# Causal attention with masked products replaced: Sigmoid shifted by 20, diagonal blocks zeroed by GpSimd and VectorE

## The diff under test

The mask product and its `maskb` are gone, and each head's `shifted` is two products instead of four, with one more row of the contraction (113): it adds 20 for every query. ScalarE takes Sigmoid of the negated value instead of Exp. The blocks in `PTS` are in another order. Then, in step `p + 8`, GpSimd zeroes what the mask hid of both diagonal blocks of the pair's first head, and VectorE multiplies those of the second by a triangle of ones and zeros; `pv` waits for both. `DEEP` is 20.0, `K_KEEP` is the place of the triangle (`np.triu` of ones) among the constants, and `cut0` and `cut1` are new semaphores.

```diff
@@ -55,12 +59,13 @@
 K_MASK = K_ID + P
 K_ROT = K_MASK + 2 * P
 K_HALF = K_ROT + 4 * NT
-NK = K_HALF + 1
-
-
-
-
-LAG_ST, LAG_PV, LAG_M = 7, 10, 5
+K_KEEP = K_HALF + 1
+NK = K_KEEP + P
+
+
+
+
+LAG_ST, LAG_CUT, LAG_PV, LAG_M = 7, 8, 10, 5
 STEPS = NP + LAG_PV - 1
 R_PTS = 10
...
@@ -238,6 +242,10 @@
             r = rden[:, :, :].rearrange("p a (k o) -> p a k o", o=1).broadcast_to((P, 2, T // 32, D))
             return eng.tensor_tensor(OPK[:, :].rearrange("p (k a d) -> p a k d", a=2, d=D), by_block(OTT[:, :, :])[:, :, :, 0:D], r, ALU.mult)
+
+        def diagonals(h):
+
+            return PTS[:, h % R_PTS, :].rearrange("p (k q) -> p k q", q=P)[:, 0:3:2, :]
         def max_slots(r):
             return MP[:, r, :, 0:2 * OCT].rearrange("p t (k h) -> p t k h", k=2)
...
@@ -362,6 +370,12 @@
                 pool.wait_ge(S["ln_var"], n * NT + t + 1)
                 nc.gpsimd.tensor_tensor(mv[:, t, 3:4], mv[:, t, 2:3], K[:, K_HALF:K_HALF + 1], ALU.pow).then_inc(S["ln_rstd"], 1)
+            def cut_first(p):
+
+                pool.wait_ge(S["pr"], 2 * p + 1)
+                own = diagonals(2 * p)
+                nc.gpsimd.affine_select(own, own, [[0, 2], [1, P]], ALU.is_ge, zero, base=0, channel_multiplier=-1).then_inc(S["cut0"], 1)
+
             def normalise(o):
                 pool.wait_ge(S["rd"], o + 1)
                 wait(pool, "on", o)
...
@@ -372,6 +386,7 @@
                 pool.wait_ge(S["oh"], o + 1)
                 nc.gpsimd.tensor_tensor(OL[:, c, :], ON[:, c, :], OH[:, c, :].bitcast(F32), ALU.subtract).then_inc(S["ol"], 1)
+            zero = nc.gpsimd.to_reg(0.0)
             rest(0, 0, 0)
             rest(0, 0, 1)
             third_piece(0, 0, 0)
...
@@ -381,6 +396,8 @@
                 third_piece(0, 0, m)
             for g in range(STEPS):
                 b, s = divmod(g, PAIRS)
+                if LAG_CUT <= g < NP + LAG_CUT:
+                    cut_first(g - LAG_CUT)
                 if b < B:
                     for m in HALF1_STEPS[b > 0].get(s, []):
                         rest(b, 1, m)
...
@@ -488,7 +505,7 @@
                 wait(act, "pv", (2 * p - R_PTS) // 4 + 1)
                 act.wait_ge(S["stt"], 2 * p + half + 1)
-                nc.scalar.activation(PTS[:, (2 * p + half) % R_PTS, :], st_pair[:, half, 0:SW], ACT.Exp, scale=-1.0).then_inc(S["pr"], 1)
+                nc.scalar.activation(PTS[:, (2 * p + half) % R_PTS, :], st_pair[:, half, 0:SW], ACT.Sigmoid, scale=-1.0).then_inc(S["pr"], 1)
             def chan_hi(o):
                 n, c = divmod(o, OCTS)
...
@@ -542,9 +559,7 @@
             w_hi(4)
             w_hi(5)
             act.wait_ge(S["k_in"], 16)
-            for name, dst, at in (("ident", identb, K_ID), ("mask", maskb, K_MASK + P)):
-                twice = K[:, at:at + P].rearrange("p (o k) -> p o k", o=1).broadcast_to((P, NT, P))
-                nc.scalar.activation(dst[:, :, :], twice, ACT.Copy).then_inc(S[name], 1)
+            nc.scalar.activation(identb[:, :], ident, ACT.Copy).then_inc(S["ident"], 1)
             sine(0, 0, DENSE[0][3])
             w_hi(6)
             first_piece(0, 0, 0)
...
@@ -700,6 +715,13 @@
                                                               op0=ALU.add, op1=ALU.min, accum_out=nb[:, g % 2, t, u + half:u + half + 1])
                     last.then_inc(S["mx"], 1)
+            def cut_second(p):
+
+                dve.wait_ge(S["pr"], 2 * p + 2)
+                own = diagonals(2 * p + 1)
+                keep = K[:, K_KEEP:K_KEEP + P].rearrange("p (o k) -> p o k", o=1).broadcast_to((P, NT, P))
+                nc.vector.tensor_tensor(own, own, keep, ALU.mult).then_inc(S["cut1"], 1)
+
             def max_pieces(g):
                 dve.wait_ge(S["mx"], OCT * g + OCT)
...
@@ -773,8 +795,9 @@
             dve.wait_ge(S["pads"], 1)
             own = QS[:, 1, :, :].rearrange("p t (o h k) -> p t o h k", h=OCT, k=P)
             for h in range(OCT):
-                last = nc.vector.memset(own[:, :, :, h, SROWS + h:SROWS + h + OCT + 1:OCT], 1.0)
-            last.then_inc(S["pads"], 1)
+                nc.vector.memset(own[:, :, :, h, SROWS + h:SROWS + h + OCT + 1:OCT], 1.0)
+            nc.vector.memset(strips[:, 0:NT, :, MROWS:MROWS + 1], DEEP)
+            nc.vector.memset(strips[:, NT:2 * NT, :, MROWS:MROWS + 1], 1.0).then_inc(S["pads"], 1)
             nc.vector.memset(MP[:, :, :, :], 0.0).then_inc(S["pads"], 1)
             for c in range(NC):
...
@@ -803,6 +826,8 @@
                     maximum(g)
                     if g % 4 == 3:
                         max_pieces(g // 4)
+                if LAG_CUT <= g < NP + LAG_CUT:
+                    cut_second(g - LAG_CUT)
                 if b > 1 and s in (1, 3):
                     layernorm(b - 2, s // 2)
                 if g >= LAG_PV + 4 and (g - LAG_PV) % 4 == 0:
...
@@ -1007,26 +1032,25 @@
                     pe.wait_ge(S[f"mq{g % 2}"], 16 * (g // 2 + 1))
                 for half in range(2):
                     wait(pe, "pr", 2 * p + half - 1)
-                    q = QT[g % OCTS][0:MROWS, 0, (2 * j + half) % OCT, :]
-                    k = QT[g % OCTS][0:MROWS, 1, (2 * j + half) % OCT, :]
+                    q = QT[g % OCTS][0:MROWS + 1, 0, (2 * j + half) % OCT, :]
+                    k = QT[g % OCTS][0:MROWS + 1, 1, (2 * j + half) % OCT, :]
                     to = st_pair[:, half, :]
-                    nc.tensor.matmul(to[:, 0:T], maskb[:, 0, :], identb[:, :, :], start=True, stop=False)
-                    nc.tensor.matmul(to[:, P:T], k[:, P:T], q[:, P:T], start=False, stop=False)
-                    nc.tensor.matmul(to[:, 0:P], k[:, 0:P], q[:, 0:P], start=False, stop=True)
-                    nc.tensor.matmul(to[:, T:SW], k[:, 0:P], q[:, P:T], start=True, stop=True).then_inc(S["stt"], 1)
+                    nc.tensor.matmul(to[:, 0:T], k[:, 0:P], q[:, 0:T], start=True, stop=True)
+                    nc.tensor.matmul(to[:, T:SW], k[:, P:T], q[:, P:T], start=True, stop=True).then_inc(S["stt"], 1)
             def pv(q):
                 b, g = divmod(q, H // 4)
                 wait(pe, "tt", q)
                 wait(pe, "mt_c", min((2 * q + LAG_PV - LAG_M) // 4 + 1, NO))
-                pe.wait_ge(S["pr"], 4 * q + 4)
+                pe.wait_ge(S["cut0"], 2 * q + 2)
+                pe.wait_ge(S["cut1"], 2 * q + 2)
                 if g == 0:
                     pe.wait_ge(S["v_sb"], b * NT + NT)
-                for key, to, blocks in ((0, slice(0, T), slice(0, 3, 2)), (1, slice(P, T), slice(1, 2))):
+                for key, to, at in ((0, slice(0, T), slice(0, T)), (1, slice(P, T), slice(T, SW))):
                     for r in range(4):
-                        probs = PTS[:, (4 * q + r) % R_PTS, :].rearrange("p (k q) -> p k q", q=P)[:, blocks, :]
+                        probs = PTS[:, (4 * q + r) % R_PTS, at]
                         last = nc.tensor.matmul(bAV[32 * r:32 * r + 32, to], V[:, b % 2, key, 4 * g + r, :], probs,
                                                 start=(key == 0), stop=(key == 1))
                 last.then_inc(S["pv"], 1)
```

More of the change, by code:

```diff
@@ L26 @@
 HUGE = 3.0e38
+DEEP = 20.0
 SLOT = 8 * D
@@ L169, in layer @@
         nb = sb("nb", [P, 2, NT, OCT], F32, ph1)
-        identb = sb("identb", [P, NT, P], BF16, ph1)
-        maskb = sb("maskb", [P, NT, P], BF16, ph1)
+        identb = sb("identb", [P, P], BF16, ph1)
         rden = sb("rden", [P, 2, T // 32], F32, ph1)
@@ L215, in layer @@
         names = """w_in0 w_in1 w_in2 w_in3 w_in4 w_in5 w_in6 w_in7 w_in8 w_in9 k_in x_in0 x_in1 x_in2 x_in3 xh0 xl0 xl1 xt_in0 xt_in1 xn_in gu_in0 gu_in1 wd_in0 wd_in1
-                   ident mask pads v_init w_hi w_lo xh xl
-                   proj vals t1 rope hi rest mid lo v_sb stk00 stk01 stk02 stk03 stk10 stk11 stk12 stk13 stk20 stk21 stk22 stk23 stk30 stk31 stk32 stk33 sc mx mp0 mp mt_t mt_c mq0 mq1 stt pr pv tt rd pk on oh ol yp
+                   ident pads v_init w_hi w_lo xh xl
+                   proj vals t1 rope hi rest mid lo v_sb stk00 stk01 stk02 stk03 stk10 stk11 stk12 stk13 stk20 stk21 stk22 stk23 stk30 stk31 stk32 stk33 sc mx mp0 mp mt_t mt_c mq0 mq1 stt pr cut0 cut1 pv tt rd pk on oh ol yp
                    res ln_dve ln_var ln_rstd y_out yt yh yl
@@ L982, in maxima @@
                 for t in range(NT):
-                    last = nc.tensor.matmul(bAV[0:MCOLS, T + t * P:T + (t + 1) * P], MP[:, g % 2, t, :], identb[:, 0, :], start=True, stop=True)
+                    last = nc.tensor.matmul(bAV[0:MCOLS, T + t * P:T + (t + 1) * P], MP[:, g % 2, t, :], identb[:, :], start=True, stop=True)
                 last.then_inc(S["mt_t"], 1)
@@ L1060, in _ @@
             pe.wait_ge(S["ident"], 1)
-            pe.wait_ge(S["mask"], 1)
             for at in (2, 3):
@@ L1170 @@
     k[:, K_HALF] = -0.5
+    k[:, K_KEEP:K_KEEP + P] = np.triu(np.ones((P, P)))
     nc = bacc.Bacc("TRN2", target_bir_lowering=False, num_devices=1)
```

## The program it belongs to

```python
scores = jnp.einsum('bqhd,bkhd->bhqk', xq, xk) * scale
causal = jnp.tril(jnp.ones((T, T), dtype=bool))
scores = jnp.where(causal[None, None], scores, NEG_INF)
probs = jax.nn.softmax(scores.astype(jnp.float32), axis=-1).astype(xq.dtype)
out = jnp.einsum('bhqk,bkhd->bqhd', probs, xv).reshape(B, T, C)
```

## Where the time went without the edit

| | before |
|---|---|
| three runs, us | 382.21, 383.49, 383.57 (median 383.49) |
| span of the profiled execution, us | 380.6 |
| mean granted TensorE clock | 0.981 |
| TensorE busy, us | 358.7 (94%) |
| VectorE busy, us | 251.5 (66%) |
| ScalarE busy, us | 205.4 (54%) |
| GpSimd busy, us | 124.6 (33%) |
| chain that ended last, by engine | PE 72%, ACT 8%, DMA 7%, POOL 4% |

### Its profile

The page is one execution under the profiler, slowest core; times in us unless marked ns, Lnnn a source line. Parts: engine busy times, 40 slices in busy tenths (PEclk is TensorE's granted clock), DMA queues, the critical chain, the costliest instruction groups (busy, mean ns, idle before and its releaser), DMA issues.

```text
span 380.6 us, 7299 instructions
## 1 busy us (share of the span) xinstructions
PE 358.7 (94%) x2474; PEld 276.6 (73%) x2474; DVE 251.5 (66%) x895; ACT 205.4 (54%) x387; POOL 124.6 (33%) x143
## 2 busy tenths in 40 slices
PE   7998698899999999997999999999999999999992
PEld 5785375677777666775777778888888888878882
DVE  5828677577668867779437458777555655467776
ACT  5975377684856767497543562464434433322221
POOL 4153126260544525383331201344332223111111
PEclk9998799999999999999999999999999999999997
DMA  7959927659291876939900400114112211001111
GB/s 261 364 92 212 171 42 106 130 93 193 53 166 32 129 159 106 197 75 184 231 26 0 146 29 0 28 52 143 43 40 83 83 28 29 0 0 57 56 55 55
DMA packets 79985, 37.59 MB, mean 99 GB/s; under 512 B 68688, under 2 KB 73168, under 8 KB 79952
## 3 DMA queue, kind: packets, MB, share of 16 engines
q1 hardware_dynamic: 77072, 35.08, 41.0%
q10 hardware_dynamic: 2880, 2.10, 2.8%
HBM read 17.24 MB, written 2.10 MB: 51 GB/s over the span
## 4 chain that ended last, share of the span: by engine, by line
PE 72%; ACT 8%; DMA 7%; POOL 4%; issue 3%; DVE 3%; SPq 2%; ACTq 0%; POOLq 0%; DVEq 0%
PE bank L906 7%; PE bank L908 6%; PE bank L907 6%; PE bank L1030 5%; PE st_pair L906 5%; PE st_pair L908 5%; PE st_pair L907 5%; DMA QT<-QS 5%; PE s_pair L906 5%; PE s_pair L908 5%; PE s_pair L907 5%; PE st_pair L1013 3%; PE bank L1135 3%; PE bank L1136 3%; DMA w_raw<-wqkvo 2%
## 5 line engine op out<-in xcount | busy, mean ns | idle before, releaser
L491 ACT ACTIVATE PTS<-st_pair 128x384 f32<-128x384 f32 x128 | 57.5, 490 | 34.0 <-PE st_pair L1016 29.0
L699 DVE CUSTOM_DVE_ANT_0 SM<-s_pair,K 128x128 bf16<-128x128 f32 (+1 forms) x172 | 52.5, 352 | 22.4 <-PE s_pair L998 22.1
L352 POOL TENSOR_TENSOR RQ<-RQ,QS 128x256 f32<-128x256 f32 x32 | 23.0, 718 | 78.0 <-ACT QS L468 77.8
L337 POOL TENSOR_TENSOR GL<-gu_raw,GH 128x1024 fp32r<-128x1024 f32 x11 | 27.0, 2452 | 65.1 <-ACT GH L531 65.1
L621 ACT ACTIVATE f_a<-f_c 128x512 f32<-128x512 f32 x22 | 13.9, 632 | 55.8 <-DVE f_c L831 55.8
L699 DVE CUSTOM_DVE_ANT_0 SM<-bank,K 128x128 bf16<-128x128 f32 x84 | 26.6, 354 | 19.1 <-PE bank L998 19.1
L1013 PE MATMUL st_pair<-identb,maskb 128*128 128x256 bf16 x128 | 35.5, 277 | 3.5 <-DMA QT<-MT 1.8
L906 PE MATMUL st_pair<-YH,GH 128*128 128x512 f32 x80 | 31.2, 390 | 0.0
L907 PE MATMUL st_pair<-YL,GH 128*128 128x512 f32 x80 | 31.1, 389 | 0.0
L908 PE MATMUL st_pair<-YH,GL 128*128 128x512 f32 x80 | 31.1, 389 | 0.0
L906 PE MATMUL s_pair<-YH,GH 128*128 128x512 f32 x76 | 29.9, 393 | 0.0
(11 more groups left out here) (150 smaller groups left out, 973.4 us busy)
## 6 DMA issues: line engine op xcount, KB each, us to landing
gu_raw<-wgu SPq DMA_DIRECT2D x11, 512.0 KB, 4.2
w_raw<-wqkvo SPq DMA_DIRECT2D x6, 512.0 KB, 9.5
wd_raw<-wd SPq DMA_DIRECT2D x11, 256.0 KB, 2.9
RES<-x SPq DMA_DIRECT2D x4, 512.0 KB, 4.0
out<-o SPq DMA_DIRECT2D x7, 256.0 KB, 2.0
XR<-xT SPq DMA_DIRECT2D x3, 512.0 KB, 5.2
w_raw<-wqkvo ACTq DMA_DIRECT2D x4, 256.0 KB, 4.7
QT<-QS SPq DMA_TRANSPOSE x64, 3.4
```

The source lines that it names most:

```text
L491: nc.scalar.activation(PTS[:, (2 * p + half) % R_PTS, :], st_pair[:, half, 0:SW], ACT.Exp, scale=-1.0).then_inc(S["pr"], 1)
L699: last = nc.vector.tensor_tensor_reduce(out=SM[:, (2 * p + half) % 3, cols], in0=bS[(2 * p + half) % 3][:, cols], in1=above, scale=1.0, sc ...
```

## Expected

The prediction took TensorE to bound the kernel between about 60 and 220 us. Of 15 us gross it gave back 7, leaving minus 8: 375.5 us, range 369 to 383.

## Timing with the edit

The kernel now needs 0.9% less time.

The changed kernel takes 380.0 us (median of 6 runs, 378.44 to 380.11) where the kernel before takes 383.4 us: the ratio is 0.991, with a 95% interval of 0.989 to 0.9935. It is 3.4 us faster. Forecast were 8, and 380.0 lies in the range of 369 to 383.

A forecast was written before the change was run, and what follows sets the result against it.

The forecast's parts named there:

- The gross gain: TensorE's stream: dropping the mask product saves 0.12 us a head, over 128 heads 15 us gross.
- VectorE's cut, taken as 0.35 us: VectorE: 64 added products of 128x256 at about 0.35 us each, from 686 ns for 128x512, 22 us in all.
- VectorE and TensorE level at 2.5 us a pair: Stretch from 140 to 180 us: both engines need 2.5 us a pair, so some gain goes back; 7 us allowed overall.
- jitter: Between the level VectorE and TensorE, 140 to 180 us: unevenness that takes back some of the gain.
- GpSimd's cuts would delay the splits a little: At each change of batch: 64 GpSimd selections delay the splits ahead of the transposes a little; no separate size.
- the bound of 718: GpSimd: each of 64 selections takes at most near the 718 ns of its two-input 128x256 operation.
- `pv` has slack for cuts made one step earlier: The second product waits for cuts made one step before it, with some slack; no size given.
- From 180 us on the whole gain counts: From 180 us on TensorE is full and VectorE half idle, so nothing of the gain is lost there.
- The way to the other side: VectorE's cut costs 0.7 us beside GpSimd, VectorE paces at 2.85 us a pair: about 390 us; chance of slower 0.10.

## Afterwards

### Why the prediction was right in direction and wrong in size

**The main cause.** The change made the kernel 3.4 us faster: the work that it takes from TensorE is worth 9.1 us and not 15 (measured with both cuts left out: 374.0 us against 383.1), and the cuts give 5.7 us back. The largest part of those 5.7 that the runs single out is VectorE's product of two SBUF operands, which stands still while GpSimd runs an operation that reads SBUF: with a transpose of the same size in its place, one SBUF operand and 440 ns at the median, the kernel took 375.7 us, 4.0 us less than with the product when each is set against the kernel before; at most 1.6 of these may be a higher granted clock. So the stalls cost 2.4 to 4.0 us.

**The gross gain, 15 us for 0.12 us a head over 128 heads, is the step that failed: it measured 9.1.** The 0.12 us is right where TensorE is the pace. A head's products went from 0.29 to 0.16 us between starts, and where the mask product was run twice, steps 16 to 36 of the pipeline (20 pairs of heads) took 4.2 us longer, and without mask and cuts 4.0 us less, against 4.8 expected. But the prediction multiplied it by all heads, from the busy share of TensorE. From step 36 to 60 the kernel without mask and cuts saved 1.0 us where 5.8 were expected, and at most 1.6 of what is missing there is its clock. TensorE's busy share was 37 to 40 of each 40 us from 60 us on, also where the chain ran over other engines: in the kernel before it passes from 121.9 to 134.6 us over ScalarE, GpSimd and a transpose DMA of 5.4 us, ahead of the scores of step 40. The end of it, from the chain of the kernel before (start, duration):

```profile
126.58 0.67 POOL RQ L352
...
129.19 5.36 DMA QT<-QS
...
134.80 0.22 PE bank L997
```

Steps 36 to 40 took 10.8 us with the mask product, 10.9 with two of them and 11.0 without any. From 40 to 60 taking it away saved 1.2 of 4.8 us; which waits took the rest was not singled out. Over the whole kernel one mask product more cost 9.2 us and one less saved 9.1.

**VectorE's cut, taken as 0.35 us (half of a 128x512 product), measured 0.42 us alone and 0.54 us in the mean.** Half of 686 ns leaves out what an instruction costs at any length: the trace of before had the like, a 128x256 subtraction of two SBUF tiles at 422 ns. What lifts the mean is mostly 14 products of 0.5 to 2.25 us. At 155.11 us one began 0.43 us into a GpSimd split of 2.40 us and ended 0.28 us after it.

The Trainium skill says of this, in "SBUF — State Buffer", section "Who interferes with whom", that a VectorE instruction with two SBUF inputs contends with a GpSimd instruction that reads SBUF, and that one with at most one SBUF input, outside the two-port modes, doesn't. This case's traces agree: 0.42 us grows to 2.25 us for the product, and the transpose stays at 0.446 us or less at all of its 64 places. The same section calls the port pair that the two share an exclusive lock; that GpSimd's operation ended at 157.08 us and the product, begun inside it, at 157.36 fits that.

**VectorE and TensorE level at 2.5 us a pair, so some of the gain goes back: 7 us were allowed and 5.7 went.** The size came near, by another road than jitter, so that is luck in part. Up to step 36 the cuts cost next to nothing: the changed kernel took 52.5 us from step 16 to 36 and the kernel without cuts 51.9. From 36 to 60, where three of GpSimd's four long splits lie (128x1024 subtractions of 2.4 us each), it took 71.5 against 66.0 us, and with the transpose 67.7. But the kernel without GpSimd's cut took 68.0 there with the same stalls in VectorE's product, so the stalls alone don't make the loss; it depends on where they fall. How small stalls add up is seen behind step 36. The changed kernel and the one with the transpose begin it at the same time (118.84 and 118.79 us). In the changed kernel a small operation on the maxima (L733) then takes 0.63 us instead of 0.17, one of the layernorm (L774) 0.90 instead of 0.62, and the product 0.70 instead of 0.43, each beside an operation of GpSimd. Behind them stands the quad's transpose (L740), for which the transposes of the maxima on TensorE wait (L1008), and then the DMA of the maxima leaves at 124.76 and holds TensorE until 130.05. The timeline of these, and of the same with a transpose for the product:

```profile
119.24 0.63 DVE L733 SCALAR_TENSOR_TENSOR MP<-nb,MP 128x16 bf16<-128x16 f32 x1
...
120.13 0.90 DVE L774 TENSOR_SCALAR Y<-RES,mv 128x512 f32<-128x512 f32 x1
...
122.84 0.70 DVE L723 TENSOR_TENSOR PTS<-PTS,K 128x256 f32<-128x256 f32 x1
...
123.46 0.44 DVE L740 STREAM_TRANSPOSE OTT<-bank 128x256 f32<-128x256 f32 x1
...
124.05 0.27 PE L1008 MATMUL bank<-identb,MP 128*72 128x128 bf16 x2 [0.90 <-DVE OTT L740]
...
124.76 0.61 ACTq L501 DMA_DIRECT2D QT<-MT  x1
...
130.05 0.28 PE L1038 MATMUL st_pair<-QT 113*128 113x256 bf16 x1 [1.67 <-DMA QT<-MT]
```

```profile
119.00 0.17 DVE L733 SCALAR_TENSOR_TENSOR MP<-nb,MP 128x16 bf16<-128x16 f32 x1
...
119.46 0.62 DVE L774 TENSOR_SCALAR Y<-RES,mv 128x512 f32<-128x512 f32 x1
...
121.89 0.43 DVE L723 STREAM_TRANSPOSE PTS<-PTS 128x256 f32<-128x256 f32 x1
...
122.25 0.40 DVE L740 STREAM_TRANSPOSE OTT<-bank 128x256 f32<-128x256 f32 x1
...
122.80 0.27 PE L1008 MATMUL bank<-identb,MP 128*72 128x128 bf16 x2 [0.32 <-DVE OTT L740]
...
123.84 0.59 ACTq L501 DMA_DIRECT2D QT<-MT  x1
...
129.95 0.22 PE L1022 MATMUL bank<-QT 96*128 96x128 bf16 x1 [0.72 <-DMA QT<-QS]
```

Before the product at 122.84 the changed kernel is already 0.95 us behind, and the product adds 0.26. In the second the DMA leaves 0.92 us earlier, and 129.95 is set by another transfer, that of the transposed keys and queries. At step 40, four steps on, the changed kernel stands at 131.8 and the other at 129.9 us. The kernel without GpSimd's cut lacks most of this (the operation of L733 took 0.18 us and the product 0.41, the one of L774 0.90) and took 11.3 us for these four steps, against 13.0 here and 11.2 with the transpose.

**GpSimd's cuts would delay the splits a little.** They cost 1.4 to 1.9 us, which isn't clear of the noise: without them the kernel took 378.2 us, 4.8 us less than before instead of 3.4, and the intervals of the two ratios overlap (0.985 to 0.991 and 0.989 to 0.9935); with GpSimd's cut as the only one it took 375.9, where it took 374.0 with neither (0.975 to 0.9865 and 0.976 to 0.979). Whether it was by delaying the splits, no run shows. The operation costs 407 ns undisturbed, well under the bound of 718.

**`pv` has slack for cuts made one step earlier.** By the trace it was little: the idle time ahead of the weight loads of `pv` grew to 9.2 us, from 5.3 us in the kernel without cuts. It was not what cost most: with the transpose, which `pv` waits for just as for the product, the kernel was 4.0 us faster. With the cuts written to a tile of their own and `pv` free of them it took 384.0 us, but that run has waits of its own and decides nothing. How much of the remaining 1.7 us this wait is stays open.

**From 180 us on the whole gain counts.** It nearly held: from step 60 on the changed kernel saved 1.9 us and the one without cuts 2.2 us, where 11 pairs of heads at 0.12 us a head make 2.6.

**The way to the other side** was the two engines slowing each other, with VectorE's cut at 0.7 us. The mechanism was there. But the cut's mean was 0.54 us, as only 14 of 64 cuts met it for long, so the cuts together took back 5.7 of 9.1 us and not all.

What stays open: how much of the time between 140 and 180 us is the granted clock (0.96 in the changed kernel and in the one without cuts, 1.00 with the transpose and without GpSimd's cut), why one run gets it and the other doesn't, and what the rest of the 5.7 us behind the stalls, 1.7 to 3.3 us, is made of.

### What to carry to other kernels

A product's price times its count is a gain only in the stretches where its engine ends last; read the chain of each stage, as a busy share of 94% stood here over stages that waited for DMA. Before work is moved to VectorE as an operation of two SBUF operands, list what GpSimd runs beside it: one of 2.4 us made a product of 0.42 us last 2.25 us here. A form that doesn't stall, as the transpose with its one SBUF operand, or work kept off VectorE while GpSimd has its long splits, is worth more than 0.1 us on the operation itself. One operand alone is no safe sign: an operation of one 128x512 tile and a scalar for each row took 0.90 us beside GpSimd instead of 0.54 to 0.62.

### What the runs showed of the hardware

- A 128x256 fp32 product of two SBUF tiles on VectorE took 0.42 us alone and up to 2.25 us beside GpSimd's operations that read SBUF (subtractions, products and the selection), ending 0.27 to 0.29 us after theirs. A 32x32 block transpose of the same size took 0.385 to 0.446 us in the same places.
- It goes the other way too: GpSimd's selection of 128x256 took 407 ns, and 0.59 to 0.67 us in 13 of the 14 cases where it started while a VectorE product was still under way (157.03 to 157.63 us, with the product ending at 157.36).
- A 128x256 bf16 product, with its weight load, took 0.12 us from start to start in a full stream and one of 128 columns 0.06 us, though each lasted 0.27 and 0.22 us: the distance of starts, not the duration, was what one more of them cost (4.2 us for 40 in steps 16 to 36).
- Sigmoid cost on ScalarE what Exp did, 488 against 490 ns for 128x384.
